# A recommender's pair products: who adds the products of a round, and how the first loads and w1 are placed

## The chip, the cores and the metric

One core of a Trainium2 chip. The metric is the time of one execution on the device in microseconds, the median of several runs. All numbers below are in microseconds unless a unit stands beside them.

## What is computed

For 2048 samples, 40 rows of 64 floats are gathered from 40 tables. For each of the 780 pairs of fields i < j the product row_i * W_ij * row_j is formed, W_ij being 64 x 64. The 780 products and 16 dense features go through three dense layers (512, 256, 1).

```python
e = jnp.stack([tbl_0[ids[:, 0]], ..., tbl_39[ids[:, 39]]], axis=1)
out = jnp.einsum('bie,fie,bif->bi', p, param, q)      # p = e[:, rowidx], q = e[:, colidx]
h = jnp.concatenate([z, dense_ctx], axis=1)
h = jnp.maximum(h @ W_top1 + b_top1, 0.0)
h = jnp.maximum(h @ W_top2 + b_top2, 0.0)
y = h @ W_top3
```

## The kernel before

The samples are done in four quarters of 512. A quarter has 200 jobs, numbered 0 to 199, and a global number j = t * 200 + n. Each field pair p (two fields, 20 pairs) is gathered by rows into `nat` with 8 indirect transfers (L434), transposed on TensorE (L587) and copied by ScalarE into `q_sb` (L471). Four fields make a quad; quad G brings jobs START[G] to START[G+1], with START = 0, 2, 8, 18, 32, 50, 72, 98, 128, 162, 200. In a job TensorE contracts one pair's columns with a chunk of weights into `u` (L616 to L623; three buffers), and VectorE multiplies `u` with the embeddings `emb_t` or `q_sb` into `prod` (L562, L567, L571, L573).

Four unit jobs make a round. The products of a round are then summed over partitions by TensorE (`sum_batch`, L647, with the pattern `four`) into `z_ps`. A round in which the second two products have not been added to the first two needs both halves, 16 matrix instructions; a round that has been added needs one, 8. Who adds is set by `added_by` (L159): a transfer with accumulate, issued by GpSimd at the end of the round (L451), for two rounds of three; nobody for every third one, except late in quarter 4, where GpSimd adds (L455). In quarter 1 nobody adds in rounds before START[6]. The sum of a round stands 13 jobs behind its end (`Z_LAG`); in quarter 1, for rounds that end up to START[6], it stands 6 jobs behind (`EARLY_LAG`). Quarter 1's jobs of quads 0 to 4 are sorted by pair, so the four rounds of quad 4 end at jobs 41, 43, 45 and 47, those of quad 5 at 53, 57, 61, 65 and 69.

Each engine runs its own list in order and waits on semaphores. GpSimd's list has, in quarter 1, the gathers of pairs 2 to 13 (96 transfers) at job 0, and those of the later pairs from job 56 on, one a job, with the transfers of rounds between them by the job at which the round ends. The first layer of a quarter runs in pieces in the next quarter, before jobs 13, 16, 19, 22, 25, 28, 31 and 34 (`h1_position`).

At the start two pairs (0 and 1) are not gathered: their tables of 1000 rows are loaded whole (`small`, L496), VectorE makes one-hot matrices from the ids (`picks`, L545), and TensorE multiplies (L600). SyncE loads ids, picks' inputs, constants (`ident`, `two`, `four`) and weights (L394 to L404); TensorE waits for all three constants before anything (`consts_loaded`). The first layer's weights `w1` are loaded at jobs 110, 114, ... 134 of quarter 1 (L409); until the picks are done their place holds the ids.

## Time and profile before

| | us |
|---|---|
| median of 3 runs (1260.41 to 1264.96) | 1260.8 |
| the profiled execution, its own time | 1262.7 |
| its span, first to last instruction | 1260.9 |
| TensorE (PE) busy, share of the span | 97% |
| VectorE (DVE) busy | 75% |
| GpSimd (POOL) busy | 59% |
| ScalarE (ACT) busy | 7% |

An engine's busy share is a mean over the span. A row of a timeline is one instruction or several equal ones in a row, with the idle time before it and what ended that. An instruction of TensorE that is pipelined with the next is counted longer than the distance between the two. A matrix product of floats is two instructions; the counts below are of instructions.

### The profile page before, as it was taken

The page shows a single profiled execution, that of the slowest core. Times are in us where ns is not written, and L with a number is a line of the kernel's source. Part 1 is how long each engine was busy: PE and PEld are TensorE (multiplying, and loading weights), DVE is VectorE, ACT ScalarE, POOL GpSimd, SP SyncE. Part 2 cuts the span into 40 slices and gives each one's busy share as a digit, 9 for nine tenths or more (in the row PEclk, how much of TensorE's full clock was granted, in tenths as well). Part 3 has the DMA queues.
Part 4 walks back from the last instruction along what each step waited for, and adds up shares of the span by engine and source line. Part 5 has one row for each costly group of instructions (what it writes and reads, how often), then busy time and mean ns, then how long its engine had stood idle before and what let it go on. Part 6 is the DMA issues. An engine that isn't in the chain of part 4 may idle for free.

```text
span 1260.9 us, 15190 instructions
## 1 busy us (share of the span) xinstructions
PE 1220.4 (97%) x6072; PEld 427.1 (34%) x6072; DVE 947.4 (75%) x872; ACT 84.6 (7%) x137; POOL 747.9 (59%) x751
## 2 busy tenths in 40 slices
PE   2899999999999999999999999999999999999999
PEld 0333333333333333333333333333333333333333
DVE  4477789888746689889864678998884568899960
ACT  0100000000100100000100100000010010000001
POOL 6777677666735656666664465666674465644420
DMA  4333389989955779998965579998995487998840
GB/s 128 94 96 96 84 195 225 257 187 218 213 118 115 169 171 220 212 200 195 224 158 128 134 173 200 217 203 195 207 211 132 106 178 176 205 211 187 187 104 1
DMA packets 76208, 212.11 MB, mean 168 GB/s; under 512 B 20030, under 2 KB 20414, under 8 KB 62186
## 3 DMA queue, kind: packets, MB, share of 16 engines
q0 software_dynamic: 35664, 134.79, 54.9%
q1 hardware_dynamic: 39818, 75.18, 18.8%
q10 hardware_dynamic: 656, 1.16, 0.3%
q8 instruction: 49, 0.80, 0.3%
q14 instruction: 21, 0.17, 0.0%
HBM read 77.88 MB, written 0.01 MB: 62 GB/s over the span
## 4 chain that ended last, share of the span: by engine, by line
PE 92%; DMA 4%; DVE 2%; SPq 1%; issue 1%; ACT 1%; DVEq 0%
PE u L621 52%; PE z_ps L647 20%; PE x_ps L658 6%; PE x_ps L587 4%; DMA w_sb<-in_w_chunks 3%; PE u L616 3%; PE u L658 2%; PE x_ps L664 2%; DVE prod L562 1%; PE x_ps L600 1%; PE u L623 1%; DMA four<-in_ones_four 1%; PE u L718 1%; ACT q_sb L471 0%; PE x_ps L670 0%
## 5 line engine op out<-in xcount | busy, mean ns | idle before, releaser
L562 DVE TENSOR_TENSOR prod<-u,emb_t 128x1024 f32<-128x1024 f32 x720 | 834.2, 1217 | 199.4 <-PE u L623 197.9
L621 PE MATMUL u<-q_sb,w_sb 64*128 64x512 f32 x1520 | 729.8, 609 | 12.9 <-ACT q_sb L471 6.9
L623 PE MATMUL u<-q_sb,w_sb 64*128 64x512 f32 x1520 | 730.4, 609 | 0.0
L434 POOL DMA_INDIRECT nat<-in_tbl,ids_sb x624 | 609.0, 976 | 193.4 <-issue 188.8
L621 PEld LDWEIGHTS u<-q_sb,w_sb 64*128 64x128 f32 x1520 | 258.6, 186 | 423.1 <-issue 246.0
L647 PE MATMUL z_ps<-prod,four 128*32 128x512 f32 x1952 | 272.1, 600 | 1.5 <-DVE prod L573 1.5
L623 PEld LDWEIGHTS u<-q_sb,w_sb 64*128 64x128 f32 x1520 | 258.5, 186 | 0.0
L451 POOL DMA_DIRECT2D prod<-prod x109 | 106.0, 973 | 240.6 <-DVE prod L562 231.4
L647 PEld LDWEIGHTS z_ps<-prod,four 128*32 128x32 f32 x1952 | 52.7, 108 | 170.2 <-issue 100.4
L471 ACT ACTIVATE q_sb<-x_ps 128x512 f32<-128x512 f32 x80 | 47.9, 599 | 625.8 <-PE x_ps L587 562.5
L658 PE MATMUL x_ps<-z_t,w_sb 128*128 128x512 f32 x168 | 78.5, 607 | 0.0
L567 DVE TENSOR_TENSOR prod<-u,q_sb 128x1024 f32<-128x1024 f32 x40 | 48.6, 1216 | 22.2 <-PE u L623 22.2
L571 DVE TENSOR_TENSOR prod<-u,q_sb 64x512 f32<-64x512 f32 x40 | 27.2, 679 | 35.0 <-PE u L618 35.0
L587 PEld LDWEIGHTS x_ps<-ident,nat 128*128 128x128 f32 x312 | 32.7, 141 | 60.6 <-issue 60.6
L587 PE MATMUL x_ps<-ident,nat 128*128 128x128 f32 x312 | 51.2, 287 | 0.0
L455 POOL TENSOR_TENSOR prod<-prod 128x1024 f32<-128x1024 f32 x14 | 32.8, 2358 | 27.4 <-DVE prod L562 27.4
L658 PEld LDWEIGHTS x_ps<-z_t,w_sb 128*128 128x128 f32 x168 | 29.9, 189 | 47.6 <-issue 47.6
L616 PE MATMUL u<-q_sb,w_sb 64*128 64x512 f32 x80 | 43.9, 628 | 0.0
L618 PE MATMUL u<-q_sb,w_sb 64*128 64x512 f32 x80 | 43.8, 628 | 0.0
L647 PE MATMUL z_ps<-prod,two 128*32 128x512 f32 x240 | 42.4, 605 | 0.0
L600 PE MATMUL x_ps<-prod,h 125*64 125x512 f32 x64 | 16.4, 672 | 24.0 <-DMA four<-in_ones_four 23.3
L493 ACT ACTIVATE z_t<-z_ps 128x512 f32<-128x512 f32 (+1 forms) x28 | 16.7, 597 | 313.6 <-PE z_ps L647 313.6
(27 smaller groups left out, 182.2 us busy)
## 6 DMA issues: line engine op xcount, KB each, us to landing
prod<-prod POOLq DMA_DIRECT2D x109, 1024.0 KB, 9.2
w_sb<-in_w_chunks SPq DMA_DIRECT2D x160, 320.0 KB
emb_t<-q_sb SPq DMA_DIRECT2D x288, 64.0 KB
nat<-in_tbl,ids_sb POOLq DMA_INDIRECT x624
w_sb<-in_w SPq DMA_DIRECT2D x7, 256.0 KB
h<-in_tbl ACTq DMA_DIRECT2D x4, 250.0 KB
w_sb<-in_ids_first SPq DMA_DIRECT2D x4, 250.0 KB
w_sb<-in_w SPq DMA_DIRECT2D x1, 512.0 KB
```

The lines of the kernel that those rows point to most:

```text
L434: nc.gpsimd.indirect_dma_start(out=nat[:, g % NAT_SLOTS, b, f, :], out_offset=None, in_=tables[2 * p + f], in_offset=bass.IndirectOffsetOn ...
L451: nc.gpsimd.dma_start(prod[:, low:low + 2, :, :], prod[:, high:high + 2, :, :], accum_op=ALU.add).then_inc(folded[FOLD_DMA[fold] % FOLD_SE ...
L471: nc.scalar.activation(q_sb[:, q_slot(t, p), :], x_ps[:], ACT.Copy).then_inc(x_taken, 1)
L562: nc.vector.tensor_tensor(prod[:, slot, :, :], u[:, j % U_SLOTS, :, :], emb_t[:, g, half:half + 1, :].to_broadcast([P, 2, QB]), ALU.mult). ...
L567: nc.vector.tensor_tensor(prod[:, slot, :, :], u[:, j % U_SLOTS, :, :], q_sb[:, s:s + 1, :].to_broadcast([P, 2, QB]), ALU.mult).then_inc(p ...
L587: mm = nc.tensor.transpose(x_ps[:, b * P:b * P + P], nat[:, g % NAT_SLOTS, b, :, :].rearrange("p a e -> p (a e)"), ident[:])
L616: nc.tensor.matmul(u[:, j % U_SLOTS, 1, :], w[0:E, :], q_sb[0:E, q_slot(t, p), :], start=True, stop=True)
L618: nc.tensor.matmul(u[:, j % U_SLOTS, 0, :], w[E:P, :], q_sb[E:P, q_slot(t, p - 1), :], start=True, stop=True).then_inc(u_ready, 1)
L621: nc.tensor.matmul(u[:, j % U_SLOTS, 0, :], w[0:E, :], q_sb[0:E, q_slot(t, p), :], start=True, stop=True)
L623: nc.tensor.matmul(u[:, j % U_SLOTS, 1, :], w[E:P, :], q_sb[E:P, q_slot(t, p), :], start=True, stop=True).then_inc(u_ready, 1)
L647: mm = nc.tensor.matmul(z_ps[32 * a:32 * a + 32, :], pattern, prod[:, PROD_SLOT[t * JOBS + n], a % 2, :], start=(half == 0 and opens(r, a) ...
L658: mm = nc.tensor.matmul(to, w1_sb[:, k, m * P:m * P + P], z_t[:, k, :], start=(k == 0), stop=(k == LAST))
```

## The change

Six things are changed. Rounds of quads 1 to 3 in quarters 2 to 4 are added by VectorE, ahead of its products of jobs 13, 16, 19, 22, 28 and 31, where TensorE runs a first-layer piece. All rounds of quads 4 to 6 (jobs 32 to 98) in quarters 2 to 4 are added by transfers; before, two of three were. In quarter 1 two of three rounds of quads 4 and 5 are added by transfers (those that end at 41, 43, 47, 53, 61 and 65); before, none. The first loads have 128 or 112 and 13 partitions instead of 125, come partly from ScalarE's queue, and the first chunk of weights comes ahead of the constants. The wait for the constants stands at the first transposed pair. `w1` is loaded from job 12 on, one part every third job, and the ids lie in `z_t`.

```diff
-W1_POSITION = 110
+W1_POSITION = 12
@@ added_by
-    if jobs != 4 or t == 0 and first < START[6] or t == QUARTERS - 1 and first >= JOBS - 13:
+    if jobs != 4 or t == 0 and first < START[4] or t == QUARTERS - 1 and first >= JOBS - 13:
         return None
+    if t > 0 and first < START[4]:
+        return "vector"
+    if t > 0 and first < START[7]:
+        return "dma"
     i = [m for m in range(len(ROUNDS)) if ROUNDS[m][1] == 4].index(r)
     if i % 3 == 2:
         return "pool" if t == QUARTERS - 1 and first > START[7] - 3 else None
...
+def place_vector_additions():
+    pieces = [h1_position(0, m, part) - JOBS for m in range(H1 // P) for part in range(2)]
+    out = {}
+    for t, r in FOLD_VECTOR:
+        at = min(n for n in pieces if n > ROUND_JOBS[t, r][-1] and (t, n) not in out)
+        out[t, at] = r
+    return out
@@ build
-        small = h1[0:PICK_ROWS, :, :].rearrange("p f (k e) -> p f k e", e=E)
-        ids_spread = w1_sb[0:PICK_ROWS, 0:2 * PICKED, :].bitcast(I32)
+        small = h1[0:PICK_ROWS, 0:2 * PICKED, :].rearrange("p f (k e) -> p f k e", e=E)
+        ids_spread = z_t[:, 0:2 * PICKED, :].bitcast(I32)
@@ SyncE
-            sp.dma_start(pick_rows_sb[:], pick_rows).then_inc(pick_rows_loaded, DMA)
             for i in range(2 * PICKED):
-                sp.dma_start(ids_spread[:, i, :], ids_first[i:i + 1, :].to_broadcast([PICK_ROWS, QB])
+                sp.dma_start(ids_spread[:, i, :], ids_first[i:i + 1, :].to_broadcast([P, QB])
                              ).then_inc(ids_spread_loaded[i], DMA)
+            load_w(0)
...
-            for g in range(W_SLOTS):
+            for g in range(1, W_SLOTS):
                 load_w(g)
-            sp.dma_start(ids_sb[:, 1:, :], ids[:, 1:, :]).then_inc(ids_rest_loaded, DMA)
...
+                if j == START[2]:
+                    sp.dma_start(ids_sb[:, 1:, :], ids[:, 1:, :]).then_inc(ids_rest_loaded, DMA)
...
-                if W1_POSITION <= j < W1_POSITION + 4 * KT and (j - W1_POSITION) % 4 == 0:
+                if W1_POSITION <= j < W1_POSITION + 3 * KT and (j - W1_POSITION) % 3 == 0:
@@ ScalarE
+            act.dma_start(pick_rows_sb[:], pick_rows).then_inc(pick_rows_loaded, DMA)
             for i in range(2 * PICKED):
-                act.dma_start(small[:, i, :, :].rearrange("p k e -> p (k e)"),
-                              tables[i].rearrange("(p k) e -> p (k e)", k=PICKS)).then_inc(small_loaded[i], DMA)
+                table = tables[i].rearrange("(p k) e -> p (k e)", k=PICKS)
+                for rows in (slice(0, PICK_PART), slice(PICK_PART, PICK_ROWS)):
+                    act.dma_start(small[rows, i, :, :].rearrange("p k e -> p (k e)"), table[rows, :]
+                                  ).then_inc(small_loaded[i], DMA)
@@ VectorE, ahead of job j
+                if (t, n) in VECTOR_ADDS:
+                    fold = t, VECTOR_ADDS[t, n]
+                    low, high = (PROD_SLOT[t * JOBS + m] for m in ROUND_JOBS[fold][:2])
+                    dve.wait_ge(prod_ready, t * JOBS + ROUND_JOBS[fold][-1] + 1)
+                    nc.vector.tensor_tensor(prod[:, low:low + 2, :, :], prod[:, low:low + 2, :, :],
+                                            prod[:, high:high + 2, :, :], ALU.add).then_inc(vector_folded, 1)
@@ TensorE
+                if g == PICKED:
+                    pe.wait_ge(consts_loaded, 3 * DMA)
...
+                    elif (t, r) in FOLD_VECTOR:
+                        pe.wait_ge(vector_folded, FOLD_VECTOR[t, r] + 1)
...
-            pe.wait_ge(consts_loaded, 3 * DMA)
             for j in range(END):
```

GpSimd's list in quarter 1 before, from the end of the gathers of job 0 on (`nat` is a gather, `prod<-prod` a round's transfer): the first round to be added is that of job 75.

```order
L434 DMA nat<-in_tbl,ids_sb 128x64 [waits x_ready]
L434 DMA nat<-in_tbl,ids_sb 128x64 x7
L434 DMA nat<-in_tbl,ids_sb 128x64 [waits x_ready]
L434 DMA nat<-in_tbl,ids_sb 128x64 x3
L451 DMA prod<-prod 128x2048 [waits prod_ready]
L434 DMA nat<-in_tbl,ids_sb 128x64 x4
```

The same place after. Four rounds' transfers stand behind the gathers of job 0 (pairs 2 to 13) and ahead of those of pair 14.

```order
L456 DMA nat<-in_tbl,ids_sb 128x64 [waits x_ready]
L456 DMA nat<-in_tbl,ids_sb 128x64 x7
L473 DMA prod<-prod 128x2048 [waits prod_ready] x4
L456 DMA nat<-in_tbl,ids_sb 128x64 [waits x_ready]
L456 DMA nat<-in_tbl,ids_sb 128x64 x5
L473 DMA prod<-prod 128x2048 [waits prod_ready]
```

What moved: the first transfer of a round stands behind the 96th gather instead of the 116th, and four come in a row.

TensorE's list in quarter 1 at jobs 46 to 50 before: a transpose (L587), contractions into `u`, and the sums over the rounds that end at jobs 41 and 43.

```order
L587 MATMUL x_ps<-ident,nat 128x128 [waits x_taken,gathered_4]
L587 MATMUL x_ps<-ident,nat 128x128 x3
L621 MATMUL u<-q_sb,w_sb 128x512 [waits prod_ready]
L623 MATMUL u<-q_sb,w_sb 128x512
L647 MATMUL z_ps<-prod,four 32x512 [waits z_copied,prod_ready]
L647 MATMUL z_ps<-prod,four 32x512 x7
L621 MATMUL u<-q_sb,w_sb 128x512 [waits prod_ready]
L623 MATMUL u<-q_sb,w_sb 128x512
L616 MATMUL u<-q_sb,w_sb 128x512 [waits prod_ready]
L618 MATMUL u<-q_sb,w_sb 128x512
L647 MATMUL z_ps<-prod,four 32x512 [waits prod_ready]
L647 MATMUL z_ps<-prod,four 32x512 x7
```

The same place after, with half the instructions in a sum and a wait for `folded_0` and `folded_1`, the semaphores of the first two transfers.

```order
L620 MATMUL x_ps<-ident,nat 128x128 [waits x_taken,gathered_4]
L620 MATMUL x_ps<-ident,nat 128x128 x3
L654 MATMUL u<-q_sb,w_sb 128x512 [waits prod_ready]
L656 MATMUL u<-q_sb,w_sb 128x512
L682 MATMUL z_ps<-prod,four 32x512 [waits z_copied,folded_0,prod_ready]
L682 MATMUL z_ps<-prod,four 32x512 x3
L654 MATMUL u<-q_sb,w_sb 128x512 [waits prod_ready]
L656 MATMUL u<-q_sb,w_sb 128x512
L649 MATMUL u<-q_sb,w_sb 128x512 [waits prod_ready]
L651 MATMUL u<-q_sb,w_sb 128x512
L682 MATMUL z_ps<-prod,four 32x512 [waits folded_1,prod_ready]
L682 MATMUL z_ps<-prod,four 32x512 x3
```

What moved: nothing stands elsewhere; the sums are shorter and wait for the transfers.

VectorE's list at the start of quarter 2 before: products alone.

```order
L562 TENSOR_TENSOR prod<-u,emb_t 128x1024 x4
L567 TENSOR_TENSOR prod<-u,q_sb 128x1024
L571 TENSOR_TENSOR prod<-u,q_sb 64x512
L573 TENSOR_TENSOR prod<-u,q_sb 64x512
L562 TENSOR_TENSOR prod<-u,emb_t 128x1024 x8
L567 TENSOR_TENSOR prod<-u,q_sb 128x1024
L571 TENSOR_TENSOR prod<-u,q_sb 64x512
L573 TENSOR_TENSOR prod<-u,q_sb 64x512
L562 TENSOR_TENSOR prod<-u,emb_t 128x1024 x12
```

The same place after.

```order
L593 TENSOR_TENSOR prod<-u,emb_t 128x1024 x4
L598 TENSOR_TENSOR prod<-u,q_sb 128x1024
L602 TENSOR_TENSOR prod<-u,q_sb 64x512
L604 TENSOR_TENSOR prod<-u,q_sb 64x512
L593 TENSOR_TENSOR prod<-u,emb_t 128x1024 x5
L578 TENSOR_TENSOR prod<-prod 128x2048
L593 TENSOR_TENSOR prod<-u,emb_t 128x1024 x3
L578 TENSOR_TENSOR prod<-prod 128x2048
L598 TENSOR_TENSOR prod<-u,q_sb 128x1024
L602 TENSOR_TENSOR prod<-u,q_sb 64x512
L604 TENSOR_TENSOR prod<-u,q_sb 64x512
L593 TENSOR_TENSOR prod<-u,emb_t 128x1024
L578 TENSOR_TENSOR prod<-prod 128x2048
```

What moved: an addition of 128 x 2048 stands among the products, here at jobs 13, 16 and 19 (`prod<-u` is a product, `prod<-prod` an addition).

## Rows read from the trace of the kernel before

**Rows 1.** The page: busy us (share) by engine; a costly group; transfers, KB, us to landing.

```profile
PE 1220.4 (97%) x6072; PEld 427.1 (34%) x6072; DVE 947.4 (75%) x872; ACT 84.6 (7%) x137; POOL 747.9 (59%) x751
...
L562 DVE TENSOR_TENSOR prod<-u,emb_t 128x1024 f32<-128x1024 f32 x720 | 834.2, 1217 | 199.4 <-PE u L623 197.9
...
prod<-prod POOLq DMA_DIRECT2D x109, 1024.0 KB, 9.2
```

**Rows 2.** Windows: start:end, us, busy us of PE, PEld, DVE, ACT, POOL, clock, DMA share, GB/s.

```profile
92.80:120.90 28.10, 27.32 (x156) 9.55 (x154) 21.09 (x20) 2.39 (x4) 21.32 (x23) 1.00 0.39 111
...
228.00:275.00 47.00, 44.13 (x240) 15.11 (x238) 39.39 (x35) 1.79 (x3) 30.13 (x31) 1.00 0.96 229
...
626.90:657.30 30.40, 30.40 (x147) 11.15 (x146) 21.52 (x21) 3.46 (x6) 22.78 (x25) 1.00 0.82 192
...
657.30:693.80 36.50, 36.50 (x144) 13.23 (x134) 16.88 (x16) 2.57 (x4) 15.96 (x17) 1.00 0.50 112
...
693.80:728.90 35.10, 35.10 (x156) 12.27 (x154) 21.21 (x20) 3.85 (x6) 18.29 (x19) 1.00 0.65 143
...
728.90:760.00 31.10, 31.10 (x164) 10.38 (x162) 25.59 (x23) 1.78 (x3) 20.54 (x22) 1.00 0.80 173
...
760.00:794.60 34.60, 33.79 (x184) 11.85 (x182) 30.33 (x28) 1.80 (x3) 21.06 (x23) 1.00 0.94 210
...
794.60:833.40 38.80, 38.80 (x208) 13.23 (x206) 34.80 (x32) 1.80 (x3) 23.99 (x25) 1.00 0.91 206
```

**Rows 3.** Timeline of GpSimd (POOL): start us, us, instruction, [idle before it, what ended that].

```profile
4.49 1.20 POOL L434 DMA_INDIRECT nat<-in_tbl,ids_sb  x1 [4.04 <-DMA ids_sb<-in_ids]
...
17.36 4.84 POOL L434 DMA_INDIRECT nat<-in_tbl,ids_sb  x1 [0.30 <-issue]
...
25.31 1.28 POOL L434 DMA_INDIRECT nat<-in_tbl,ids_sb  x1 [0.30 <-issue]
...
108.65 0.94 POOL L434 DMA_INDIRECT nat<-in_tbl,ids_sb  x1 [0.30 <-issue]
...
128.63 0.94 POOL L434 DMA_INDIRECT nat<-in_tbl,ids_sb  x1 [0.30 <-issue]
...
129.87 0.94 POOL L434 DMA_INDIRECT nat<-in_tbl,ids_sb  x1 [0.30 <-issue]
...
378.52 0.98 POOL L451 DMA_DIRECT2D prod<-prod  x1 [6.93 <-DVE prod L562]
```

**Rows 4.** Timeline of TensorE (PE), quarters 1 and 3.

```profile
114.08 1.92 PE L647 MATMUL z_ps<-prod,four 128*32 128x512 f32 x16
...
125.39 1.92 PE L647 MATMUL z_ps<-prod,four 128*32 128x512 f32 x16
...
244.27 0.69 PE L621 MATMUL u<-q_sb,w_sb 64*128 64x512 f32 x1 [2.87 <-DMA w_sb<-in_w_chunks]
...
742.89 1.06 PE L647 MATMUL z_ps<-prod,four 128*32 128x512 f32 x8
```

**Rows 5.** DMA view of 378.4 to 387: busy tenths in 40 slices; one queue's share.

```profile
DMA  0000000990990990990990990990090058712925
...
q0 software_dynamic: 269, 1.18, 69.0%
```

**Rows 6.** Timeline of VectorE (DVE), quarters 1 and 2.

```profile
15.66 6.42 DVE L545 TENSOR_SCALAR prod<-w_sb,pick_rows_sb 125x512 f32<-125x512 int32 x16 [3.43 <-DMA w_sb<-in_ids_first]
...
22.61 6.24 DVE L545 TENSOR_SCALAR prod<-w_sb,pick_rows_sb 125x512 f32<-125x512 int32 x15 [0.52 <-DMA w_sb<-in_ids_first]
...
347.81 3.49 DVE L562 TENSOR_TENSOR prod<-u,emb_t 128x1024 f32<-128x1024 f32 x3 [4.18 <-PE u L623]
...
353.42 1.22 DVE L567 TENSOR_TENSOR prod<-u,q_sb 128x1024 f32<-128x1024 f32 x1 [2.13 <-PE u L623]
```

**Rows 7.** Waits of TensorE: us in total, times, longest.

```profile
PE x_ps L600 <- DMA four<-in_ones_four: 23.3, 1, 23.3
```

**Rows 8.** Timeline of ScalarE (ACT), quarter 1.

```profile
113.12 0.60 ACT L471 ACTIVATE q_sb<-x_ps 128x512 f32<-128x512 f32 x1 [2.76 <-PE x_ps L587]
```

More of the change, by code:

```diff
@@ L34 @@
 PICKS = SMALL // PICK_ROWS
+PICK_PART = 112
 JOB_LIST = []
@@ L172 @@
 ROUND_END = {(t, jobs[-1]): r for (t, r), jobs in ROUND_JOBS.items() if len(jobs) == 4}
-FOLD_DMA, FOLD_POOL = {}, {}
+FOLD_DMA, FOLD_POOL, FOLD_VECTOR = {}, {}, {}
 for _t, _n in sorted(ROUND_END):
@@ L179 @@
         FOLD_POOL[_t, _r] = len(FOLD_POOL)
+    elif added_by(_t, _r) == "vector":
+        FOLD_VECTOR[_t, _r] = len(FOLD_VECTOR)
 def place_products():
@@ L245, in y_position @@
     return (t + 1) * JOBS + 56
+def place_vector_additions():
[5 more added lines that the diff above has]
+    return out
+VECTOR_ADDS = place_vector_additions()
 def build(nc, tables, ids, ids_first, pick_rows, w_chunks, w1, b1, w2, b2, w3, dense_t, identity, ones_two, ones_four, out):
@@ L307, in build @@
         pool_folded = sem("pool_folded")
+        vector_folded = sem("vector_folded")
         summed = sem("summed")
@@ L407, in _ @@
                     spread_pair(t, p)
-                if W1_POSITION <= j < W1_POSITION + 4 * KT and (j - W1_POSITION) % 4 == 0:
-                    k = (j - W1_POSITION) // 4
-                    if k == 0:
-                        sp.wait_ge(picked, 2 * PICKED * PICKS)
+                if j == START[2]:
+                    sp.dma_start(ids_sb[:, 1:, :], ids[:, 1:, :]).then_inc(ids_rest_loaded, DMA)
+                if W1_POSITION <= j < W1_POSITION + 3 * KT and (j - W1_POSITION) % 3 == 0:
+                    k = (j - W1_POSITION) // 3
                     sp.dma_start(w1_sb[:, k, :], w1[:, k, :]).then_inc(mlp_weights_loaded, DMA)
-                if j == W1_POSITION + 4 * KT:
+                if j == W1_POSITION + 3 * KT:
                     sp.dma_start(w2_sb[:], w2).then_inc(mlp_weights_loaded, DMA)
@@ L544, in _ @@
                             dve.wait_ge(ids_spread_loaded[2 * p + f], DMA)
-                        nc.vector.tensor_scalar(picks[:, p * PICKS + k, f, :], ids_spread[:, 2 * p + f, :],
+                        nc.vector.tensor_scalar(picks[:, p * PICKS + k, f, :], ids_spread[0:PICK_ROWS, 2 * p + f, :],
                                                 pick_rows_sb[:, k:k + 1], None, ALU.is_equal).then_inc(picked, 1)
@@ L595, in pick_pair @@
                 for f in range(2):
-                    pe.wait_ge(small_loaded[2 * p + f], DMA)
+                    pe.wait_ge(small_loaded[2 * p + f], 2 * DMA)
                 for k in range(PICKS):
```

## The prediction

> **What bounds the kernel now.** I read the page's busy shares first: TensorE is busy for 97% of a 1260.9 us span, VectorE 75%, GpSimd 59% [rows 1]. The reader is to see that one engine sets the end, so an instruction taken from TensorE is worth its time there, as long as nothing that it then waits for comes later. So I went on to who could be later. The windows of the third quarter, cut at the quads, show it [rows 2]: in quad 4 (jobs 32 to 50) and quad 5 (50 to 72) the 16 DMA engines are busy 65% and 80% of the time, but in quad 6 (72 to 98) 94%, in quad 7 91%. The reader is to see that TensorE is full everywhere while the transfers are nearly full from quad 6 on. Third, the timeline of GpSimd's queue in the first quarter [rows 3]: gathers start at 4.49 us and follow each other every 1.25 us (0.94 busy and 0.30 of issue), and the 96th of them ends at 129.57. An addition by transfer is issued from the same queue.
>
> **The change part by part.**
>
> *What a round is worth.* A sum over a round that has been added takes 8 matrix instructions instead of 16: 1.06 us against 1.92 (the rows at 742.89 and 114.08) [rows 4], so 0.86 us of TensorE.
>
> *Quarter 1, jobs 32 to 72: a new wait.* Six rounds, those that end at jobs 41, 43, 47, 53, 61 and 65, are now added by transfers. Their sums keep their places, six jobs after the end of the round. The order shows that GpSimd issues the first four of these transfers behind all 96 gathers of job 0, so the first can't be issued before 129.87, where the 97th gather stands now [rows 3]. A lone transfer of this kind (issued at 378.52) has its packets done about 6.5 us later, by the window's 40 slices of 0.215 us [rows 5], and the page gives 9.2 as the median to landing [rows 1]. I take 8: landing at 137.9. TensorE stands at that sum at 114.08 today [rows 4], so it waits some 23.8 us. Queued behind it on TensorE is everything: contractions, transposes, sums; VectorE, ScalarE and SyncE wait for those in turn. From there on: the lone transfer keeps the DMA engines for some 5.4 us (69% of a window of 8.6 us is 5.9, less some gathers) [rows 5], so the second lands near 143.3 and the third near 148.7. TensorE's first sum ends at 138.9 and two more jobs at 140.8; then it waits again until 143.3. With a sum (0.9), two jobs (1.9), the whole sum of the round that ends at 45 (1.9), two jobs and a last sum it is at 150.6, where it is at 127.2 now (125.39 and a sum of 1.85) [rows 4]: 23.4 late. The next three rounds have six jobs, 8 to 9 us at this pace, for a job's product, the issue and a landing of 8: each waits 1 to 3 us and saves 0.86, which brings the lag to about 26. **Term A: +26.** Its bounds come from the gathers. The picks of VectorE at the start held one gather for 4.84 us and four more by 0.3 [rows 3, 6]. Without any of that, 96 times 1.25 from 4.49 end at 124.5, and A is 21. If every pick held them, for some 13 us instead of 5 (two blocks of 6.42 and 6.24 and one pick) [rows 6], A is 34.
>
> *The first loads.* TensorE's first matmul waits until 23.28 for the last constant [rows 7]. With the loads over all engines and the wait for the constants moved behind the picks it can start sooner by a good part of that. I count nothing for it: the gathers of pair 11 end at 109.59 and its copy starts at 113.12 [rows 3, 8], so at most 3.5 us could reach job 47, and there the transfer of term A is late anyway. It is issued by a queue that starts at 4.49 in both kernels.
>
> *A rule that speaks against this part.* The row: a gather that started at 17.36 ended at 22.20, just behind VectorE's block of picks, which ended at 22.08; in the next block gathers took 1.25 to 1.28 instead of 0.94 [rows 3, 6]. The Trainium skill, "SBUF — State Buffer", section "Who interferes with whom", says that a VectorE instruction in a 2-port mode and GpSimd exclude each other for the whole instruction, and the box on the "DVE blocks DMA" trap above it that descriptors of GpSimd's transfers then can't be written. By that rule, with picks in one block from the start, A is 34 and the sum 1290; by the second block of rows it stays at 26. The first block agrees with the rule, the second only in part.
>
> *w1 from job 12 instead of 110.* The load of quarter 1 that now falls into quads 7 and 8 meets 96% of DMA share there, and TensorE waits 2.87 us for a chunk of weights at 244.27 [rows 2, 4]. Early in the quarter the engines have room: 39% at jobs 32 to 50 [rows 2]. **Term B: -2.9** (between 0 and -2.9).
>
> *Quarters 2 to 4, TensorE's part.* Six rounds of quads 1 to 3 go to VectorE; two of them are summed whole now. Five of the fifteen rounds of quads 4 to 6 are summed whole now and go to transfers. So 7 rounds in each quarter, 21 in all. **Term C: 21 x -0.86 = -18.1.**
>
> *VectorE's additions.* No row of before shows one: 128 x 2048, both inputs from SBUF. From above two products of 1024 elements, 2 x 1217 ns [rows 1]; nothing below 1217, and no gain beyond C, since nobody waits for VectorE there. They stand at jobs 13, 16, 19, 22, 28 and 31, behind VectorE's waits for a first-layer piece: 4.18 us at job 13 and 2.13 at job 16 [rows 6], and so on by turns, three long and three short. In a long one an addition fits, in a short one it sticks out by 0.3, with finished buffers of u ahead of TensorE. I take 0; without that cover it is 9 x 0.3 = 2.7 in all. Queued behind an addition is the next product, and nobody else. The Trainium skill, "VectorE: DVE Perf Modes", "The perf-mode tier table", has 2293 ns for a float tensor_tensor of 2048 elements; by that estimate 0.2 would stick out.
>
> *The transfers of quads 4 to 6.* Work of the DMA engines in quads 5 and 6 now: 0.80 x 31.1 + 0.94 x 34.6 = 57.4 us [rows 2]. Four more transfers of 5.4 make 79.0 (the fifth is in quad 4, which has room). TensorE's time for them is 65.7 less four rounds, 62.3. The excess, 16.7, can be late by what a landing has to spare: 13 jobs at 34.6/26 are 17.3 us, less the usual 9.2, so 8.1. The remaining 8.6 us a quarter is a wait of TensorE for the last sums of quad 6. That is the upper end: in a crowded stretch a packet's time is counted with that in which another queue shares its engine, by how much no row shows, and with enough of that the wait is 0. I take 5.5, nearer to the upper end, because 94% without any added transfer leaves only 2 us free in quad 6. **Term D: 3 x 5.5 = +16.5**, ends 0 and 26. Four transfers of quads 1 to 3 fall away, but where the share is 50 to 82% [rows 2] that gives nothing.
>
> **The sum.** 1260.9 + 26 - 2.9 - 18.1 + 16.5 = 1282.4. The profiled execution took 1262.7 in all, and the runs' median is 1260.8, so I take the span as it stands: 1282.
>
> **Rivals.**
> 1. The DMA engines have room after all (D is 0): 1266. For it: at 94% TensorE's sums still run back to back, 8 instructions in 1.06 us [rows 4]; against it the share itself [rows 2]. Chance 0.2.
> 2. The picks hold the gathers, as the rule above has it: 1290. For it the 4.84 us, against it the second block. Chance 0.15.
> 3. Faster: the gathers end before TensorE comes to job 47, and the late transfer is none. The point from which it decides: 96 gathers by 105, 1.05 us each. Then the six rounds save 5.2, the start up to 3.5, and the sum is 1260.9 - 8.7 - 2.9 - 18.1 + 16.5 = 1248. Against it: 0.94 busy and 0.30 between them stand in every row from 30 to 150 us. Chance 0.04.
> 4. The change doesn't do what it says: the order shows the folds, the moved w1 and the additions, so only its price is open. Chance nil.
>
> **How the numbers follow.** My case, A near 26 and D between 8 and 26, has a chance of 0.55 and a middle of 1282. Rival 1 has 0.2, rival 2 0.15, rival 3 0.04; 0.06 are left for a D beyond its end. A and D at their low ends give 1261, at their high ends 1300. The range that leaves out 2 in 10 is 1264 to 1299. A measurement of this kernel tells about 0.5% (6.3 us) from no change: up to 1254.5 is faster, up to 1267.1 the same. Faster 0.05 (rival 3 and a little of the ends), same 0.14 (most of rival 1), slower 0.81.
>
> **What the profile after would show.** A: a wait of TensorE of 20 to 30 us near 112 us, ended by a transfer prod<-prod, with GpSimd's first such row near 130. If that row stands before 110, A is wrong. B: no wait for a chunk of weights behind 200 us. C: 27 rounds with 8 instructions less, 216 in all. D: in quarters 2 to 4 TensorE waits for transfers at jobs 96 to 108, 3 to 9 us a quarter, with a DMA share near 1 in quad 6; if quads 5 and 6 take less than 63 us together, D is wrong. First loads: the first matmul near 10 us, and nothing of it left at job 47.

## The result and the profile after

The changed kernel takes 1309.6 us (median of 4 runs, 1302.8 to 1317.1) where the kernel before takes 1262.9 beside it: a ratio of 1.037 [1.030, 1.043]. The profiled execution has a span of 1308.7 us, 47.8 more than before. The forecast was slower, but 1282, and the range ended at 1299.

The page of the changed kernel (busy us by engine; clock in 40 slices, in tenths; the row of VectorE's additions; transfers, KB, us to landing), against [rows 1]:

```profile
PE 1218.6 (93%) x5856; PEld 427.4 (33%) x5856; DVE 987.7 (75%) x890; ACT 84.5 (6%) x137; POOL 775.9 (59%) x760
...
PEclk9897799999999999999999999999999999999999
...
L578 DVE TENSOR_TENSOR prod<-prod 128x2048 f32<-128x2048 f32 x18 | 41.3, 2295 | 0.1
...
prod<-prod POOLq DMA_DIRECT2D x118, 1024.0 KB, 10.1
```

TensorE has 216 instructions fewer and is busy for almost the same time; its share fell from 97% to 93%. So the loss is waiting, and some of TensorE's work ran slower: its granted clock is below nine tenths in three slices.

Where it is lost can be read by position. A quad begins here with VectorE's product of its first job; the table gives how long a quad lasts, in us ("1, whole" is counted from the span's start).

| quarter, quad (jobs) | before | after | difference |
|---|---|---|---|
| 1, start of quad 4 | 92.8 | 88.7 | -4.1 |
| 1, quad 4 (32 to 50) | 28.1 | 57.0 | +29.0 |
| 1, quad 5 (50 to 72) | 34.1 | 44.2 | +10.0 |
| 1, quad 8 (128 to 162) | 47.2 | 44.3 | -2.9 |
| 1, whole | 325.5 | 357.9 | +32.4 |
| 3, quads 3 and 4 | 36.4, 35.1 | 35.6, 34.3 | -0.9 each |
| 3, quad 5 | 31.1 | 29.4 | -1.7 |
| 3, quad 6 (72 to 98) | 34.6 | 38.0 | +3.4 |
| 3, quad 7 (98 to 128) | 38.8 | 43.1 | +4.3 |
| 3, quad 8 | 44.3 | 45.7 | +1.4 |
| 2 / 3 / 4, whole | | | +6.4 / +5.7 / +3.3 |

Quarter 1 first. TensorE's timeline there, the rows with a wait (start, us, instruction, in brackets the idle time before it and what ended that):

```profile
112.91 1.11 PE L620 MATMUL x_ps<-ident,nat 128*128 128x128 f32 x4 [4.46 <-DMA nat<-in_tbl,ids_sb]
...
138.62 1.94 PE L682 MATMUL z_ps<-prod,four 128*32 128x512 f32 x8 [22.59 <-issue]
...
161.15 1.07 PE L682 MATMUL z_ps<-prod,two 128*32 128x512 f32 x3 [3.94 <-DMA prod<-prod]
...
177.93 1.06 PE L682 MATMUL z_ps<-prod,four 128*32 128x512 f32 x8 [2.31 <-DMA prod<-prod]
...
186.49 1.42 PE L682 MATMUL z_ps<-prod,four 128*32 128x512 f32 x8 [3.08 <-issue]
```

and GpSimd's, against [rows 3]:

```profile
9.81 1.28 POOL L456 DMA_INDIRECT nat<-in_tbl,ids_sb  x1 [0.31 <-issue]
11.40 8.80 POOL L456 DMA_INDIRECT nat<-in_tbl,ids_sb  x1 [0.30 <-issue]
...
130.36 0.94 POOL L456 DMA_INDIRECT nat<-in_tbl,ids_sb  x1 [0.30 <-issue]
131.31 2.77 POOL L473 DMA_DIRECT2D prod<-prod  x3
```

The reader sees the forecast wait of 22.6 us at the sum of job 47, ended by a transfer that was issued behind the 96th gather at 131.31 (the profile calls the end "issue"; by the packets' sizes the first transfer's 1024 KB had ended at about 138.5). Then there are three waits more, one for each of the later transfers (the last of them also called "issue": its transfer was issued at 175.59), and one ahead of them all, for a gather.

TensorE's clock falls behind some of the waits. Windows of the changed kernel, columns as in [rows 2] (the clock is the third number from the right):

```profile
161.00:166.00 5.00, 4.85 (x18) 1.47 (x20) 0.00 (x0) 0.00 (x0) 0.00 (x0) 0.50 0.15 51
...
186.50:190.50 4.00, 4.00 (x14) 1.33 (x16) 0.54 (x1) 0.00 (x0) 2.12 (x3) 0.57 0.32 92
...
480.00:494.40 14.40, 9.72 (x51) 3.13 (x48) 9.89 (x10) 0.60 (x1) 8.83 (x9) 1.00 1.04 223
494.40:498.00 3.60, 3.53 (x10) 1.65 (x12) 1.23 (x1) 0.00 (x0) 0.00 (x0) 0.54 0.99 231
498.00:503.00 5.00, 5.00 (x30) 1.68 (x26) 4.63 (x5) 0.00 (x0) 3.01 (x3) 1.00 0.99 232
```

Behind these waits (3.94, 3.08 and 4.75 us) TensorE is granted about half of its 2.4 GHz, 1.2, for some us, and then all of it again. In 494.40:498.00 that costs 1.7 us (0.46 of 3.6). Not every wait has that: one of 1.82 us that ended at 52.94 was followed by 0.62 (53 to 57 us), one of 1.82 us that ended at 534.57 by 1.00 (534 to 538).

Quarters 2 to 4: what TensorE waited for from 357 us to the end (us in total, times, longest), and its timeline where quarter 2 has those waits:

```profile
PE u L654 <- DMA w_sb<-in_w_chunks: 18.8, 8, 4.8
PE z_ps L682 <- DMA prod<-prod: 4.1, 2, 2.3
PE z_ps L682 <- DVE prod L593: 3.6, 2, 2.5
```

```profile
494.47 1.22 PE L654 MATMUL u<-q_sb,w_sb 64*128 64x512 f32 x1 [4.75 <-DMA w_sb<-in_w_chunks]
...
534.57 1.07 PE L682 MATMUL z_ps<-prod,four 128*32 128x512 f32 x8 [1.82 <-DMA prod<-prod]
...
541.81 1.75 PE L682 MATMUL z_ps<-prod,four 128*32 128x512 f32 x8 [2.55 <-DVE prod L593]
```

The view names VectorE at 541.81, but the last product that this sum needs had ended 18 us before; the transfer that it needs was issued at 523.68. The largest wait of each quarter is not for a transfer but for the weights of jobs 75 to 79, at the start of quad 6 (494.47, and alike at 801.94 and 1108.44). Before, all waits for weights in these three quarters came to 2.8 us. Windows of quads 5, 6 and 7 of quarter 3, against the last three of [rows 2]:

```profile
765.90:795.30 29.40, 29.40 (x148) 9.85 (x146) 25.57 (x23) 1.78 (x3) 19.92 (x21) 1.00 0.94 206
795.30:833.30 38.00, 33.52 (x168) 11.93 (x166) 30.42 (x28) 1.79 (x3) 24.88 (x26) 0.96 1.02 226
833.30:876.40 43.10, 39.81 (x200) 13.45 (x198) 34.98 (x31) 1.79 (x3) 25.35 (x27) 0.96 1.01 229
```

The DMA engines went from 0.80, 0.94 and 0.91 to 0.94, 1.02 and 1.01: nothing is left of their time.

### The profile page after: what moved, and what is told of

Read it like the earlier page. It is cut to its first block, busy times and chain, and to the rows that moved or that the text cites. A ratio compares the mean times of both kernels' runs of the same rounds, so it can differ in the third digit from the quotient of the medians.

```text
span 1308.7 us, 14810 instructions
## 1 busy us (share of the span) xinstructions
PE 1218.6 (93%) x5856; PEld 427.4 (33%) x5856; DVE 987.7 (75%) x890; ACT 84.5 (6%) x137; POOL 775.9 (59%) x760
## 4 chain that ended last, share of the span: by engine, by line
PE 78%; DMA 9%; POOL 6%; issue 4%; DVE 3%; DVEq 0%; ACT 0%
PE u L654 45%; PE z_ps L682 16%; POOL nat L456 6%; PE x_ps L693 6%; DMA w_sb<-in_w_chunks 5%; DMA prod<-prod 4%; PE x_ps L620 3%; DVE prod L593 3%; PE u L649 2%; PE u L693 2%; PE x_ps L699 2%; PE u L656 1%; PE u L752 1%; PE x_ps L705 0%; DMA nat<-in_tbl,ids_sb 0%
## 5 line engine op out<-in xcount | busy, mean ns | idle before, releaser
L654 PE MATMUL u<-q_sb,w_sb 64*128 64x512 f32 x1520 | 745.5, 619 | 25.9 <-DMA w_sb<-in_w_chunks 18.8
L656 PE MATMUL u<-q_sb,w_sb 64*128 64x512 f32 x1520 | 745.9, 620 | 0.0
L456 POOL DMA_INDIRECT nat<-in_tbl,ids_sb x624 | 628.0, 1006 | 192.0 <-issue 189.4
L654 PEld LDWEIGHTS u<-q_sb,w_sb 64*128 64x128 f32 x1520 | 264.6, 190 | 447.7 <-issue 266.7
L682 PE MATMUL z_ps<-prod,four 128*32 128x512 f32 x1736 | 253.4, 609 | 37.8 <-issue 26.1
L473 POOL DMA_DIRECT2D prod<-prod x118 | 115.0, 984 | 262.9 <-DVE prod L593 262.5
L656 PEld LDWEIGHTS u<-q_sb,w_sb 64*128 64x128 f32 x1520 | 264.5, 190 | 0.0
L682 PEld LDWEIGHTS z_ps<-prod,four 128*32 128x32 f32 x1736 | 46.2, 109 | 192.2 <-issue 110.8
L493 ACT ACTIVATE q_sb<-x_ps 128x512 f32<-128x512 f32 x80 | 47.8, 597 | 668.9 <-PE x_ps L620 628.7
L682 PE MATMUL z_ps<-prod,two 128*32 128x512 f32 x240 | 43.2, 616 | 3.9 <-DMA prod<-prod 3.9
L649 PE MATMUL u<-q_sb,w_sb 64*128 64x512 f32 x80 | 44.0, 630 | 0.0
L651 PE MATMUL u<-q_sb,w_sb 64*128 64x512 f32 x80 | 44.0, 630 | 0.0
L578 DVE TENSOR_TENSOR prod<-prod 128x2048 f32<-128x2048 f32 x18 | 41.3, 2295 | 0.1
L515 ACT ACTIVATE z_t<-z_ps 128x512 f32<-128x512 f32 (+1 forms) x28 | 16.7, 597 | 320.6 <-PE z_ps L682 320.6
```

The costliest lines, as they stand in the source:

```text
L456: nc.gpsimd.indirect_dma_start(out=nat[:, g % NAT_SLOTS, b, f, :], out_offset=None, in_=tables[2 * p + f], in_offset=bass.IndirectOffsetOn ...
L473: nc.gpsimd.dma_start(prod[:, low:low + 2, :, :], prod[:, high:high + 2, :, :], accum_op=ALU.add).then_inc(folded[FOLD_DMA[fold] % FOLD_SE ...
L493: nc.scalar.activation(q_sb[:, q_slot(t, p), :], x_ps[:], ACT.Copy).then_inc(x_taken, 1)
L649: nc.tensor.matmul(u[:, j % U_SLOTS, 1, :], w[0:E, :], q_sb[0:E, q_slot(t, p), :], start=True, stop=True)
L651: nc.tensor.matmul(u[:, j % U_SLOTS, 0, :], w[E:P, :], q_sb[E:P, q_slot(t, p - 1), :], start=True, stop=True).then_inc(u_ready, 1)
L654: nc.tensor.matmul(u[:, j % U_SLOTS, 0, :], w[0:E, :], q_sb[0:E, q_slot(t, p), :], start=True, stop=True)
```

## The experiments

Times are medians where an interval stands, else one run; the kernel before took 1262.5 to 1267.6 beside them (medians), so terms of a few us are read from the traces, by the position of a quad against the kernel before, as in the table above.

**1. Quarter 1 as before, the rest changed.**

```diff
-    if jobs != 4 or t == 0 and first < START[4] or ...
+    if jobs != 4 or t == 0 and first < START[6] or ...
```

> The changed kernel, but quarter 1 adds by transfers only from job 72 on, as before; first loads, w1 from job 12 and quarters 2 to 4 stay changed. Theory (the six transfers queued behind the gathers of job 0 are the whole loss of quarter 1): the wait at the sum of job 47 and the three behind it go, quads 4 and 5 of quarter 1 are back at 28 and 34 us, quarter 1 ends 7 us earlier than before (the start 4.1, w1 2.9) where the change has it 32 later, and the run takes 1309.6 - 39 = 1270. Rival (the loads that were moved into the early jobs of quarter 1 hold it up, whoever adds): the loss stays, 1300 to 1315, and TensorE waits there for gathers or copies in place of transfers.

Measured: 1278.7 (span 1276.9). Quarter 1 ends 0.7 us earlier than before, where the change ends 32.4 later: the six transfers cost 33.1. The rival falls, but not whole: without any transfer quad 4 still takes 34.2 us instead of 28.1. At 113.03 TensorE waits 4.45 us for a gather, and in 114 to 124 us its clock is 0.83. So 3.9 us of head start become 2.2 us of delay, and the run stays 8.7 above the 1270 expected.

**2. Jobs 32 to 98 of quarters 2 to 4 as before, quarter 1 changed.**

```diff
-    if t > 0 and first < START[7]:
-        return "dma"
```

> The changed kernel, but jobs 32 to 98 of quarters 2 to 4 add two rounds of three by transfers, as before; quarter 1 stays changed. Theory (five more transfers a quarter overfill the DMA engines): quads 6 and 7 of quarters 2 to 4 are back at their lengths of before (the loss of 9.8, 7.7 and 6.7 us there is gone), each of these quarters ends 1.7 us earlier than before against itself by the two VectorE rounds, and the run takes 1309.6 - 15.3 - 5.2 = 1289. Rival (VectorE's additions or finished products that come late are what quads 6 and 7 wait for): the loss stays and five rounds of 0.86 us in each of three quarters come on top, 1320.

Measured: 1284.4. Quarters 2 to 4 together end 5.1 us earlier than before against themselves, where the change loses 15.4: that is 0.86 us for each of the six rounds that were summed whole before and are VectorE's now, and no loss in quads 6 and 7 (differences of 0.5, -0.1 and -0.3 us in quad 6, none in 7). TensorE's waits for weights are at 2.8 us again. The added transfers cause the loss there, VectorE's additions none of it. Quad 5 of quarter 1, the same code as in the changed kernel, took 39.8 us here and 44.2 there: that part varies from run to run. Quarter 1 ends 26.7 later than before in this trace, not 32.4, so the six transfers cost 27.4 here and 33.1 there.

**3. First loads, w1 and VectorE's additions alone** (both edits above).

> The changed kernel without any of the added transfers: quarter 1 from job 72 on as before, and jobs 32 to 98 of quarters 2 to 4 two rounds of three. What is left is the first loads, w1 from job 12 and VectorE's additions. Theory (the transfers are the whole loss, VectorE's additions are hidden): the start gives 4.1, w1 2.9 and six rounds of 0.86 us 5.2, together 12 us less than before: 1251. Rival (the parts gain only while something else is late, so that their gain is lost again to the next wait): 1259 to 1263, no difference from before.

Measured: 1258.8, ratio 0.995 [0.994, 0.997]. Both expectations miss in part: w1 gives its 2.9, and VectorE's rounds give 5.2 in quads 3 and 4, of which quad 6 takes 1.7 back with waits for weights (4.4 us, 2.8 before). But the first loads give nothing; quad 5 of quarter 1 starts 2.6 us later than before. TensorE's first matmul stands at 8.57 instead of 23.28, quad 0 begins 15.3 us earlier, and then TensorE waits for gathers. Its timeline, the two longest of four such waits:

```profile
53.54 1.12 PE L618 MATMUL x_ps<-ident,nat 128*128 128x128 f32 x4 [4.96 <-DMA nat<-in_tbl,ids_sb]
...
113.44 0.65 PE L618 MATMUL x_ps<-ident,nat 128*128 128x128 f32 x4 [4.24 <-DMA nat<-in_tbl,ids_sb]
```

**4. w1 and VectorE's additions alone**, on the kernel before: here the first loads are as before, too.

> The kernel before with w1 from job 12 and VectorE's additions alone; the first loads stay as they were, and no transfer is added. Theory (the earlier first matmul is paid back with more than it gave: TensorE runs into gathers that come no earlier, waits 4 to 5 us three times, and runs at half clock behind each wait, 2.6 us lost in all): 2.9 and 5.2 us less than before without that loss, 2.6 us below the kernel with the first loads (1258.8): 1256 to 1258, a ratio of 0.9935 to before. Rival (the first loads cost nothing, the 2.6 us are the price of w1 at job 12 among the gathers): as fast as the kernel with the first loads, a ratio of 0.995 or above.

Measured: 1255.4, ratio 0.991 [0.989, 0.994]. Quarter 1 ends 3.6 us earlier, against 0.3 with the first loads: those cost 3.3 us. The mean clock is 1.0, and no gather is waited for. The theory is borne out, 0.6 us below its range.

**5. All rounds by transfers in quads 4 and 5 alone**: the kernel of experiment 3 with the changed kernel's line for transfers back in this form.

```diff
-    if t > 0 and first < START[7]:
+    if t > 0 and first < START[6]:
```

> As the kernel with first loads, w1 and VectorE's additions alone, but with every round of quads 4 and 5 (jobs 32 to 72) of quarters 2 to 4 added by a transfer and quad 6 at two of three. Theory (what counts is the room of the DMA engines where a transfer runs; quads 4 and 5 have 35% and 20% of it): the two or three rounds more gain their 0.86 us each, 5 to 8 us in all, on top of 12: 1244. Rival (work is carried on from quad 5 into quad 6, which has no room, so that the weights of quad 6 come late in any case): TensorE waits 4 to 5 us in quad 6 in each quarter, as in the changed kernel, 1256 to 1260.

Measured: 1267.6, ratio 1.001 [0.999, 1.003]. The theory falls: against the kernel before, quads 3 to 5 give their 0.9, 0.9 and 1.7 us, and quad 6, where nothing was added, takes 4.0, 5.8 and 5.5 us more. The rival's waits came; its 1256 to 1260 is too low, as it was worked out from 1251 for experiment 3, which took 1258.8. What TensorE waited for from 357 us on:

```profile
PE u L654 <- DMA w_sb<-in_w_chunks: 13.7, 3, 5.1
```

Three waits, one a quarter, all for weights at the start of quad 6. The transfers of quads 4 and 5 use up the room ahead of them.

**6. All rounds by transfers in quad 6 alone**: as experiment 5, with the line in this form.

```diff
-    if t > 0 and first < START[7]:
+    if t > 0 and START[6] <= first < START[7]:
```

> As the kernel with first loads, w1 and VectorE's additions alone (1258.8), but with every round of quad 6 (jobs 72 to 98) of quarters 2 to 4 added by a transfer, those that end at 83 and 95 too; quads 4 and 5 stay at two of three. Theory (the DMA engines' work over quads 5 to 7 is what is too much, so each added transfer costs about its own share of it wherever it is): the weights at the start of quad 6 are not late, but sums in quads 6 and 7 and a chunk there wait, 2 to 5 us a quarter beyond the 1.7 that the rounds save: 1260 to 1268. Rival (all hangs on the chunk at the start of quad 6, which only transfers of quads 4 and 5 delay): the two rounds give 1.7 us a quarter, 1253 to 1255.

Measured: 1266.7. Quad 6 loses nothing, quad 7 takes 4.1, 6.8 and 3.9 us more, with waits for weights and sums:

```profile
PE u L654 <- DMA w_sb<-in_w_chunks: 8.4, 8, 1.7
PE z_ps L682 <- DVE prod L593: 6.0, 3, 2.4
PE z_ps L682 <- DMA prod<-prod: 4.5, 3, 1.8
```

The theory's side. Against experiment 3, quarters 2 to 4 take 12.4 us more here and 8.6 in experiment 5; with the rounds saved added back (5.2 and 7.7) that is 17.6 and 16.3, so two transfers a quarter in quad 6 cost about as much as three in quads 4 and 5, only later. The loss doesn't hang on one chunk. The time of the run hides a part of that: its quarter 1, with the code of experiment 3, ends 4.9 us earlier than before and not 0.3. The longest gather beside the picks took 3.66 us here, behind five of 1.24 to 1.28, and 9.59 there. So what the first loads are worth varies from run to run.

**7. Weights asked for earlier**, on the kernel of experiment 1.

```diff
-CHUNK = 5
-W_SLOTS = 3
+CHUNK = 4
+W_SLOTS = 4
```

> As the kernel with quarter 1 whole (1278.7, waits for weights of 23.0 us in quarters 2 to 4), but weights in chunks of 4 jobs with four buffers in place of chunks of 5 with three: the same bytes, each chunk asked for two jobs (2.7 us) further ahead. Theory (in quad 6 a chunk that was ahead by 10 jobs is late by up to 4.8 us, as it shares full DMA engines with the transfers; a longer lead hides that): the waits for weights fall from 23 us to below 10, transfers are late by 1 to 3 us in their place, and the run takes 1264 to 1270. Rival (the engines' work as such is too much, so whatever is asked earlier only makes something else late): the waits move to the transfers of quad 6 and the run stays at 1276 to 1282.

Measured: 1275.5, 0.5 us under the rival's range. What TensorE waited for in quarters 2 to 4 moved, from 23.0 us for weights and 1.2 for transfers in experiment 1 to

```profile
PE z_ps L682 <- DMA prod<-prod: 11.6, 7, 2.5
PE z_ps L682 <- DVE prod L593: 7.2, 3, 2.8
PE u L654 <- DMA w_sb<-in_w_chunks: 6.0, 3, 2.7
```

and quads 6 and 7 together lose 8.9, 6.9 and 5.8 us. All waits of TensorE there add up to 28.5 us, against 28.6 in experiment 1, though the three quarters take 4.6 us less. What is late is a matter of order; that something is late is the DMA engines' work.

**8. The queue ahead of the first transfers shortened**, on the changed kernel.

```diff
-        return 0 if p < 2 * NAT_SLOTS else START[6] - 16 + 8 * (p - 2 * NAT_SLOTS) + n
+        return 0 if p < 12 else 48 + n % 8 if p == 12 else START[6] - 16 + 8 * (p - 13) + n
```

> The changed kernel, but the gathers of pairs 12 and 13 of quarter 1 stand at jobs 48 to 55 and 56 to 63, one a job, and not all at job 0, so that GpSimd comes to the first transfers 16 gathers (20 us) earlier, at 111 us. Theory (the wait at the sum of job 47 is the queue behind the gathers): 22.6 us of wait there become 2 to 5, since the transfer lands 7 to 8 us behind its issue, and the run takes 1309.6 - 20 to 23 = 1288. Rival (the six transfers meet too much other traffic in quarter 1, w1 among it, and land late wherever they are issued): the wait stays above 12 us and the run above 1298.

Measured: 1302.2. The theory's wait is right, its sum is not; the rival has the sum, but not by its wait of 12 us. TensorE's timeline:

```profile
119.45 1.93 PE L682 MATMUL z_ps<-prod,four 128*32 128x512 f32 x8 [3.06 <-issue]
...
143.56 1.07 PE L682 MATMUL z_ps<-prod,two 128*32 128x512 f32 x3 [3.65 <-DMA prod<-prod]
```

22.59 us became 3.06, so the queue of gathers was that wait. But the waits of the later three transfers stayed (3.65, 2.40 and 2.76 us; quad 5 still takes 9.3 us more than before), and in quad 7 a new one of 4.32 us came. All later pairs of the quarter are gathered 8 jobs later in this edit too; that this made the new wait was not tried.

**9. and 10. The late three of quarter 1 alone, with six and with ten jobs of lag**, on the changed kernel.

```diff
-    if jobs != 4 or t == 0 and first < START[4] or ...
+    if jobs != 4 or t == 0 and first < START[5] or ...
...
-        return end - 1 + EARLY_LAG
+        return end - 1 + (EARLY_LAG if end <= START[5] else LATER_LAG)
```

> The changed kernel, but of the six rounds of quarter 1 only the three that end at jobs 53, 61 and 65 are added by transfers; the three that end at 41, 43 and 47 are summed whole. Theory (six jobs, 8 to 9 us, are too little for a product, an issue and a landing of 9 to 10 us, whatever stands ahead): each of the three sums waits 2 to 4 us and one or two stretches at half clock follow, so quads 5 and 6 of quarter 1 take 5 to 9 us more than with quarter 1 whole, and the run 1282 to 1287 where that one took 1278.7. Rival (the backlog of the first three transfers made the later ones late): no waits, the three rounds give their 2.6 us, 1276.

> As the kernel before it (three rounds of quarter 1 by transfers), but the sums of rounds that end in jobs 51 to 72 of quarter 1 stand ten jobs behind their round in place of six. Theory (the lag is what is short): 14 us from the end of a round to its sum, no wait for a transfer in quarter 1, quad 5 takes 1.7 to 2.6 us less than the 34.1 of before, 1276. Rival (the DMA engines have no room there): waits of 2 us and more stay.

Measured: 1287.2 and 1277.6. With six jobs of lag quad 5 takes 43.2 us, 9.1 more than before, with waits of 4.68, 2.34 and 1.19; with ten (second edit) it takes 31.5, 2.7 less, and no sum of the quad waits more than 0.3 us. So the tail is the lag, not a backlog of the first three and not the DMA engines, which are 0.74 busy there (124 to 157 us). The theory of both holds.

**11. and 12. Comparisons that don't hold the gathers**, on the kernel of experiment 3.

```diff
-nc.vector.tensor_scalar(picks[...], ids_spread[...], pick_rows_sb[:, k:k + 1], None, ALU.is_equal)
+nc.vector.tensor_tensor(picks[...], ids_spread[...], pick_rows_sb[:, k:k + 1].to_broadcast([PICK_ROWS, QB]), ALU.is_equal)
```

> The kernel with first loads, w1 and VectorE's additions alone (1258.8), but the 32 comparisons that pick rows at the start are tensor_tensor instructions against a broadcast column in place of tensor_scalar ones. Theory (the gather that took 9.59 us was held by VectorE's tensor_scalar instructions, which run in a mode that shuts GpSimd out of SBUF; the pairwise form does not): each comparison takes 0.6 us in place of 0.4, the first stage 6 us longer, but no gather takes more than 1.3 us, the eightieth ends 8 us earlier (103), the wait of 4.24 us at 113 and the half clock behind it go, and quarter 1 ends 6 to 10 us earlier: 1250. Rival (any VectorE work holds GpSimd's gathers, or the hold comes from elsewhere): a gather is held for the whole of the longer comparisons, 10 to 18 us, and the run takes 1262 to 1270.

> The kernel with first loads, w1, VectorE's additions and pairwise comparisons once more, timed against the kernel before in rounds. Theory: 12 to 13 us less than before, a ratio of 0.990 (0.988 to 0.992), 5 us below the kernel with w1 and VectorE's additions alone, because quarter 1 starts early and the gathers are not held. Rival (the single look flattered it): 1255, as that kernel.

Measured: 1250.1, and in the second run 1250.2 with a ratio of 0.987 [0.985, 0.990]: 1.3% below the kernel before, a little more than expected. VectorE's block of comparisons in the pairwise kernel, the longest gather beside it, and the gather that was held in experiment 3:

```profile
7.21 19.38 DVE L568 TENSOR_TENSOR prod<-z_t,pick_rows_sb 125x512 f32<-125x512 int32 x31 [0.38 <-DMA z_t<-in_ids_first]
```

```profile
8.24 1.08 POOL L454 DMA_INDIRECT nat<-in_tbl,ids_sb  x1 [0.30 <-issue]
```

```profile
9.89 9.59 POOL L454 DMA_INDIRECT nat<-in_tbl,ids_sb  x1 [0.30 <-issue]
```

A comparison takes 625 ns instead of 400, and no gather takes more than 1.08 us beside them, where one took 9.59 in experiment 3. In the five traces with pairwise comparisons the longest is 1.46; in the ten with the first loads and the old comparisons it is 3.66 to 9.99. Quad 5 of quarter 1 starts 5.2 to 5.9 us earlier than before. One wait for a gather stays (4.3 to 4.5 us near 104 us) with half clock behind it, which experiment 11 had expected to go.

**13., 14. and 15. That wait filled with matmuls that nothing reads**, on the pairwise kernel: 32 of them in the first, 17 in the others, ahead of TensorE's wait for the gathers; the third also has the late three of quarter 1 with ten jobs of lag.

```diff
+                if (t, p) == (0, 11):
+                    for _ in range(17):
+                        nc.tensor.matmul(x_ps[:, 0:P], ident[:], ident[:], start=True, stop=True)
```

> As the kernel with pairwise comparisons (1250.1), but TensorE does 32 matmuls of 128 x 128 into the bank that the transposes of pair 11 of quarter 1 overwrite next, ahead of its wait of 4.49 us for their gathers at 104 us; nothing reads them. Theory (the granted clock falls to 0.5 for some us because TensorE idled): the filler takes most of the wait, the clock stays at 1.00 from 100 to 114 us where it is 0.72 and 0.81 now, and quarter 1 ends 1 to 2 us earlier: 1248.5. Rival (the clock falls for another reason, or the filler outlasts the wait): no gain, 1250 to 1252.

> As the kernel whose wait was filled with 32 matmuls (they took 7.41 us, 2.9 to 3.4 us beyond the wait), but with 17, some 3.9 us, so that the fill ends about when the gathers land at 104.5 to 105. Theory (the half clock comes from TensorE standing still): the clock stays at 1.00 from 100 to 114 us, jobs 32 to 50 of quarter 1 take 1.5 to 2 us less than the 34.0 to 35.4 of the unfilled kernel, and the run 1248.5. Rival: they take as long as unfilled and the run 1250.

> As the kernel with 17 filling matmuls, and in quarter 1 the three rounds that end at jobs 53, 61 and 65 are added by transfers with their sums ten jobs behind. Theory: quad 5 of quarter 1 takes 2.6 us less, as it did with the longer lag before, and nothing else waits: 1246, 14 to 16 us less than before, a ratio of 0.985. Rival: transfers in quarter 1 make the weights or w1 late, 1249 or more.

Measured: 1250.4, 1246.8 and 1248.6, ratios of 0.988 [0.986, 0.991], 0.988 [0.985, 0.990] and 0.989 [0.987, 0.992]. By these ratios the three and the unfilled one can't be told apart. The traces can: windows of the unfilled kernel

```profile
100.00:108.00 8.00, 3.72 (x16) 1.13 (x16) 3.12 (x4) 0.60 (x1) 6.16 (x7) 0.84 0.42 104
108.00:114.00 6.00, 6.00 (x42) 1.61 (x36) 3.39 (x4) 0.00 (x0) 4.49 (x5) 0.92 0.40 98
```

and of the one with 17 matmuls

```profile
100.00:108.00 8.00, 8.00 (x62) 5.33 (x62) 4.36 (x5) 0.60 (x1) 6.17 (x7) 1.00 0.41 104
108.00:114.00 6.00, 6.00 (x42) 1.85 (x36) 3.05 (x5) 0.00 (x0) 4.48 (x6) 1.00 0.46 123
```

The clock stays up when TensorE doesn't stand still, and quad 4 takes 32.1 us instead of 34.0. With 32 it stays up too, but the fill outlasts the wait (7.41 us) and quad 4 takes 35.3. In the third kernel quad 5 of quarter 1 gives 1.6 us, and quad 6 of quarter 3 lost 3.0 at a chunk of weights that came 2.2 us late: no gain in all. Its rival had named late weights, but in quarter 1; that the transfers of quarter 1 made this chunk late is not shown.

## Why the prediction was wrong in size

By the positions, the 47.8 us are these terms:

| term | forecast | measured | from |
|---|---|---|---|
| A, six transfers of quarter 1 | +26 | +33.1 (27.4 in experiment 2) | experiment 1 against the change |
| first loads | 0 | +2.2 (-2.0 in experiment 6) | experiments 1 and 6, less w1 |
| B, w1 from job 12 | -2.9 | -2.9 | quad 8 of quarter 1 |
| C, 21 rounds | -18.1 | -18.1 counted | 216 instructions fewer |
| VectorE's additions | 0 | 0 | quads 1 to 4, experiment 2 |
| D, transfers of quads 4 to 6 | +16.5 | +33.4 | quarters 2 to 4, +15.4 and C |
| sum | +21.5 | +47.7 | |

- **What bounds the kernel**: right. TensorE sets the end, and in quarters 2 to 4 what it waits for comes over full DMA engines.
- **A, the first wait**: right in place, cause and size: landing 138.5 (forecast 137.9), 22.6 us (23.8). Of A, 22.8 us lie in quad 4 (29.0 less the 6.2 that experiment 1 has too), where 23.4 were forecast.
- **A, the tail**: mis-sized. The step "each waits 1 to 3 us and saves 0.86, which brings the lag to about 26" allowed 2.6 for the three later rounds; they took 10.3. Their waits add up to 9.3 less 2.6 of savings; the landing was 8.8 us from issue and not 8 (issue 152.2, landing 161.0), and two stretches at half clock (4 us, from the windows) were not in the sum. Experiments 9 and 10 show the lag of six jobs as the cause. How much it costs varies: in experiment 2, with the same quarter 1, quad 5 took 4.4 us less and the whole of A came to 27.4, near the forecast. D varies less: 33.4 to 35.7 in the five traces with these quarters 2 to 4 (the changed kernel, experiments 1 and 8 to 10).
- **First loads**: "nothing of it left at job 47" was right, counting nothing for it was not. That a gather would be the next thing that is late stood there; that a wait for it costs more than it takes, since the clock falls behind it, did not. By experiment 6 the term can also be a gain.
- **B, C and VectorE's additions**: as forecast. The 2295 ns agree with the 2293 that the Trainium skill has ("VectorE: DVE Perf Modes", "The perf-mode tier table"), and they were hidden: quads 1 and 2 of quarters 2 to 4, where they begin, last as long as before, and quads 3 and 4 are shorter by just the 0.86 us of a round.
- **D**: the mechanism was right (DMA share near 1, TensorE waits in quads 6 and 7; quads 5 and 6 took 67.4 us together, over the 63 named), the size was off: 11.1 us a quarter against 5.5, and over the upper end of 8.6. The step that failed is "The excess, 16.7, can be late by what a landing has to spare", which took 8.1 us off; taking 5.5 of the 8.6 left, for packets that are counted while they share an engine, took off 3.1 more. That slack belongs to the transfers alone. The chunks of weights go over the same engines and had none: before, they were already up to 1.1 us late. So the wait came at job 75 and not at jobs 96 to 108, where only a part of it was (the 1.82 and 2.55 us of quarter 2). And quad 7, at 0.91, could not work the rest off.
- A balance over the whole stretch would have come nearer. DMA work in quads 5 to 7 of quarter 3 is 0.80 x 31.1 + 0.94 x 34.6 + 0.91 x 38.8 = 92.7 us before; four transfers of the 5.4 that was taken make it 114.3. TensorE needs 104.5 - 5 x 0.86 = 100.2 there: an excess of 14.1 a quarter, where 11.1 came. After, the share was near 1 in the whole stretch: 0.94 x 29.4 + 1.02 x 38.0 + 1.01 x 43.1 = 109.9 us of work in 110.5. That says that the engines did not stand still, and gives 4.3 for each of the four transfers. Experiments 5 and 6 agree, since the two parts of the transfers cost about the same wherever they run, and experiment 7, since asking earlier moved the waits and didn't shorten them.
- By the rows, the 33.4 are 24.2 us of waits more than before (28.5 against 4.3) and some 8 us at half clock (five stretches, behind 494, 542, 801, 842 and 1108 us, of 1.5 to 1.7 us each). How much would have been waiting without the half clock can't be said, as the DMA engines were full at the same time.
- **Rival 2** (the picks hold the gathers): its mechanism is real, its price was not 8 us. One gather was held for 8.80 us to the end of the picks; two that began within the picks passed in 1.24 and 1.28. But the gathers also began 1.5 us earlier, so the 96th ended at 131.30, 1.7 later than before. **Rival 1** (D is 0) and **rival 3** (faster) fell.

The Trainium skill, "SBUF — State Buffer", "Who interferes with whom", says that `tensor_scalar` can take a 2-port mode that shuts GpSimd out, and that `tensor_tensor` has none and contends, with both inputs in SBUF, with GpSimd's reads alone. Experiment 11 agrees: the one form held a gather for 9.59 us, the other, with both inputs in SBUF, none. The rule is one of single instructions; here a gather was held over a row of them, while others (two in the changed kernel, five in experiment 6) passed beside them in 1.24 to 1.28 us.

## What to carry to other kernels

When a shared resource is nearly full, balance its work over the whole stretch that it has to carry, against the time of the engine that sets the end; slack of one user (here the landing of a transfer) does not protect another (here the weights) that shares it. An earlier start of one step is lost again while a queue that a later step needs, here the gathers at 1.25 us each, runs at its own pace: look for what TensorE would wait for next. And price a wait of TensorE with the time at half clock behind it.
